# A six-stage decoder in which work of the coming stage is done inside the last head or group of the stage before it

### What does this kernel compute?

```python
x = x + _L0_attn_ref(_layernorm(x), ...)                 # Mamba-2 mixer
x = x + _L0_xattn_ref(_layernorm(x), ctx_4096, ctx_4096, mask_BxSxS2_ff1, wq, wk, wv, wo)
x = x + _L0_ffn_ref(_layernorm(x), weight_int8, scales, zeros, bias)
x = x + _L1_attn_ref(_layernorm(x), wq, wk, wv, wo)      # causal self-attention
x = x + _L1_xattn_ref(_layernorm(x), ctx_4096, mask_1x1xSxS2_ff0, Wq, Wk, Wv, Wo, q_norm_w, k_norm_w)
x = x + _L1_ffn_ref(_layernorm(x), q_packed, q_scales, q_zeros, delta_weight, bias)

# _L0_xattn_ref: 32 query heads and 8 key/value heads of 128
q, k, v = rope(query @ wq), rope(key @ wk), value @ wv
scores = einsum('bhgqd,bhkd->bhgqk', q, k) / sqrt(128)
out = softmax(where(mask, scores, -1e9)) @ v
return out @ wo

# _L0_ffn_ref
mn, mx = minimum(min(x, -1), 0), maximum(max(x, -1), 0)
scale = maximum((mx - mn) / 255, EPS)
zp = clip(-128 - round(mn / scale), -128, 127)
xq = (clip(round(x / scale) + zp, -128, 127) - zp) * scale
w_dq = (weight_int8 - zeros) * scales                    # by groups of columns
return xq @ w_dq.T + bias
```

### What does the change do?

The change holds buffers across stages and moves work over three boundaries. The context is loaded and transposed, its low parts are taken and the first head's query weights are split inside the last half-group of the Mamba stage, so that the block with the ct_ tiles is gone. Row statistics for the next stage are taken row by row as soon as a row of X is final, in the Mamba stage and in both cross-attentions. In the last head of the first cross-attention, VectorE also takes each row's smallest and largest value, and the weight of the first linear stage is loaded, dequantised, transposed and split there; that stage then starts with its rows. The quantisation grid is computed in two halves of four rows, one at the end of the cross-attention and one behind the first rows of the linear stage. In the first step behind the last projection of both cross-attentions (first_drained), TensorE computes the last scores ahead of the output projection that was due. What the diff below leaves out is the renaming of buffers to the held ones, semaphores, and the mirror images of the shown pieces on ScalarE.

```diff
--- before.py
+++ after.py
...
+        held = Held(nc, whole, B, KT, T, D)
+        mamba_layer(nc, t, X, ident, held)
+        cross_attention(nc, t, X, ident, held, layer=0)
+        quantised_linear(nc, t, X, ident, held, layer=0)
+        self_attention(nc, t, X, ident, held)
+        cross_attention(nc, t, X, ident, held, layer=1)
+        quantised_linear(nc, t, X, ident, held, layer=1, out=out)
...
+        self.ctx_hi, self.ctx_lo = (sb("held_" + n, [P, KT, T], F32R) for n in ("ctx_hi", "ctx_lo"))
+        self.wide_hi, self.wide_lo = (sb("held_" + n, [P, KT, D], F32R) for n in ("wide_hi", "wide_lo"))
+        self.raw_a = sb("held_raw_a", [P, KT, D])
+        self.raw_kv = sb("held_raw_kv", [P, 2, D])
+        self.mv = sb("held_mv", [P, B, 2])
+        self.rstd = sb("held_rstd", [P, B])
+        self.power = sb("held_power", [P, 1])
...
+    def take(self, dve, b):
+        row = self.stats[:, 6 * b:6 * b + 6]
+        self.nc.vector.bn_stats(row, self.X[:, b, :]).then_inc(self.stats_done, 1)
+        dve.wait_ge(self.stats_done, b + 1)
+        self.nc.vector.bn_aggr(self.held.mv[:, b, :], row).then_inc(self.mv_done, 1)
+    def factor(self, pool, b):
+        rstd = self.held.rstd[:, b:b + 1]
+        pool.wait_ge(self.mv_done, b + 1)
+        self.nc.gpsimd.tensor_scalar(rstd, self.held.mv[:, b, 1:2], 1.0, LN_EPS, ALU.mult, ALU.add).then_inc(self.pow_done, 1)
+        pool.wait_ge(self.pow_done, b + 1)
+        self.nc.gpsimd.tensor_tensor(rstd, rstd, self.held.power[:], ALU.pow).then_inc(self.rstd_done, 1)
...
+    def span(self, dve, cols):
+        vec, h = self.nc.vector, self.held
+        for extreme in (h.low[:, cols], h.high[:, cols]):
+            self.link(dve, vec.tensor_tensor(extreme, extreme, h.mv[:, cols, 0], ALU.subtract))
+            self.link(dve, vec.tensor_tensor(extreme, extreme, h.rstd[:, cols], ALU.mult))
+        self.link(dve, vec.tensor_scalar(h.low[:, cols], h.low[:, cols], 0.0, None, ALU.min))
+    def size(self, dve, cols):
+        vec, h = self.nc.vector, self.held
+        eps32 = float(np.finfo(np.float32).eps)
+        self.link(dve, vec.scalar_tensor_tensor(out=h.step[:, cols], in0=h.high[:, cols], scalar=0.0, in1=h.low[:, cols],
+                                                op0=ALU.max, op1=ALU.subtract))
+        self.link(dve, vec.tensor_scalar(h.step[:, cols], h.step[:, cols], 1.0 / (self.QMAX - self.QMIN), eps32, ALU.mult, ALU.max))
+        self.link(dve, vec.reciprocal(h.per_step[:, cols], h.step[:, cols]))
+        self.link(dve, vec.tensor_tensor(h.zero[:, cols], h.low[:, cols], h.per_step[:, cols], ALU.mult))
+    def bounds(self, dve, cols):
+        vec, h = self.nc.vector, self.held
+        zero = h.zero[:, cols]
+        self.link(dve, vec.tensor_scalar(zero, zero, self.ROUND, -self.ROUND, ALU.add, ALU.add))
+        self.link(dve, vec.tensor_scalar(zero, zero, -1.0, self.QMIN, ALU.mult, ALU.add))
+        self.link(dve, vec.tensor_scalar(zero, zero, self.QMIN, self.QMAX, ALU.max, ALU.min))
+        self.link(dve, vec.tensor_scalar(h.least[:, cols], zero, -1.0, self.ROUND + self.QMIN, ALU.mult, ALU.add))
+        self.link(dve, vec.tensor_scalar(h.most[:, cols], zero, -1.0, self.ROUND + self.QMAX, ALU.mult, ALU.add))
...
-                norm.factors(pool)
                 pool.wait_ge(s_in, 16 * N_IN)
-                if layer == 0:
-                    size = D // groups
-                    pool.wait_ge(s_deq, 1)
-                    nc.gpsimd.tensor_tensor(grouped(weight[:], size), grouped(weight[:], size),
-                                            per_group(zeros[:], size), ALU.subtract).then_inc(s_deq, 1)
-                    pool.wait_ge(s_deq, 2)
-                    nc.gpsimd.tensor_tensor(grouped(weight[:], size), grouped(weight[:], size),
-                                            per_group(scales[:], size), ALU.mult).then_inc(s_deq, 1)
...
-                norm.statistics(dve)
                 if layer == 0:
-                    grid()
+                    grid = Grid(nc, held, s_grid)
                     norm.row(dve, 0, s_plain)
                     for b in range(B):
                         if b + 1 < B:
                             norm.row(dve, b + 1, s_plain)
                         quantise_row(b)
+                        if b == 0:
+                            grid.span(dve, slice(B // 2, B))
                         if b == 1:
-                            split_weight()
+                            grid.size(dve, slice(B // 2, B))
+                        if b == 2:
+                            grid.bounds(dve, slice(B // 2, B))
...
-                turn_weight()
...
-        if layer == 0:
-            transpose_context(nc, t["ctx_4096"], ident, ctx_hi, ctx_lo, norm, lambda sp: load_qkv(sp, 0))
...
+        def last_row(i, s):
+            last = isinstance(i, int) and i + 1 == KVH // 2
+            return s - B if last and B <= s < PAIR else None
+        def next_weight(i, s):
+            last = isinstance(i, int) and i + 1 == KVH // 2
+            return s - B - 6 if layer == 0 and last and B + 6 <= s < B + 6 + KT else None
...
+                if layer == 0:
+                    sp.wait_ge(s_read, KVH * NW - made)
+                    sp.dma_start(held.raw_kv[:, 0].bitcast(I32).rearrange("p (c i) -> p c i", i=D // 4),
+                                 t["L0_ffn_weight_int8"].rearrange("(c p) i -> p c i", p=P)).then_inc(s_fin, 16)
+                    sp.dma_start(scales, t["L0_ffn_scales"].rearrange("(c p) g -> p c g", p=P)).then_inc(s_fin, 16)
+                    sp.dma_start(zeros, t["L0_ffn_zeros"].rearrange("(c p) g -> p c g", p=P)).then_inc(s_fin, 16)
+                    sp.wait_ge(s_fin, 48)
...
+                def turn_next_weight(c, n):
+                    pe.wait_ge(s_deq, 3)
+                    pe.wait_ge(s_qkT, min(n, N))
+                    if c >= 2:
+                        pe.wait_ge(s_flo, c - 1)
+                    for o in range(KT):
+                        last = nc.tensor.transpose(ps_T[:, c % 2, o * P:(o + 1) * P], raw_a[:, o, c * P:(c + 1) * P], ident[:])
+                    last.then_inc(s_fT, 1)
...
+                def first_drained():
+                    n = N
+                    turn(n - 1, KVH // 2 - 1, PAIR)
+                    scores(n - 1)
+                    turn_probs(n - 2)
+                    output(n - 3, KVH // 2 - 1, PAIR - 3)
+                    values(n - 2, PAIR - 2)
+                    if next_weight(KVH // 2 - 1, PAIR) is not None:
+                        turn_next_weight(next_weight(KVH // 2 - 1, PAIR), n)
...
+                    if next_weight(i, s + 2) == 0:
+                        act.wait_ge(s_fin, 48)
+                        nc.scalar.activation(raw_a[:], codes, ACT.Copy).then_inc(s_deq, 1)
...
+                    if next_weight(i, s + 1) == 0:
+                        dequantise()
+                    if last_row(i, s - 4) is not None:
+                        row_statistics.factor(pool, last_row(i, s - 4))
...
+                def final_row(n, b):
+                    dve.wait_ge(s_added, n + 1)
+                    row_statistics.take(dve, b)
+                    if layer == 0:
+                        nc.vector.tensor_reduce(held.low[:, b:b + 1], X[:, b, :], AX_X, ALU.min).then_inc(s_range, 1)
+                        nc.vector.tensor_reduce(held.high[:, b:b + 1], X[:, b, :], AX_X, ALU.max).then_inc(s_range, 1)
...
+                    if last_row(i, s - 3) is not None:
+                        final_row(n - 3, last_row(i, s - 3))
+                    if layer == 0 and isinstance(i, int) and i + 1 == KVH // 2 and s == PAIR + 1:
+                        dve.wait_ge(s_range, B)
+                        dve.wait_ge(row_statistics.rstd_done, B // 2)
+                        grid.span(dve, slice(0, B // 2))
+                        grid.size(dve, slice(0, B // 2))
+                        grid.bounds(dve, slice(0, B // 2))
...
+                def load_context(c):
+                    if c >= 4:
+                        sp.wait_ge(s_ctT, c - 3)
+                    sp.dma_start(ct_rows[c % 4], t["ctx_4096"][c]).then_inc(s_ct[c % 4], 16)
+                def load_next(b):
+                    if b == 3:
+                        sp.wait_ge(s_act, 2 * G * NT)
+                    if b < 5:
+                        for c in (2 * b - 6, 2 * b - 5):
+                            load_context(c)
+                    if b < 7:
+                        return
+                    sp.wait_ge(s_wT, G * NW)
+                    for dst, name, n in ((held.raw_a[:], "wq", D), (held.raw_kv[:, 0].rearrange("p (c d) -> p c d", d=P), "wk", P),
+                                         (held.raw_kv[:, 1].rearrange("p (c d) -> p c d", d=P), "wv", P)):
+                        sp.dma_start(dst, t["L0_xattn_" + name].rearrange("(c p) f -> p c f", p=P)[:, :, 0:n]).then_inc(s_rawq, 16)
...
+                def turn_context(b):
```

(88 more changed lines are left out.)

245 lines of the change are left out of this document (169 added, 76 removed).

### What does the profiler show before the change?

How to read it: one execution, slowest core, us unless ns; L and a number is a source line. 1 busy time by engine, 2 the same in 40 slices (tenths; PEclk the granted TensorE clock), 3 DMA queues, 4 the chain that set the end, 5 groups by cost and what they waited for, 6 DMA issues and landing times. The chain is left out here.

```text
span 3511.7 us, 60075 instructions
## 1 busy us (share of the span) xinstructions
PE 3248.0 (92%) x20044; PEld 2735.2 (78%) x20044; DVE 2436.7 (69%) x4298; ACT 1965.3 (56%) x4210; POOL 758.9 (22%) x805
## 2 busy tenths in 40 slices
PE   5799999999999999999699999996799799999995
PEld 4688878888877888888578888885577588888884
DVE  5577777777777777777667767777666466666665
ACT  5476767767676776767544444442466344444441
POOL 3112121211112121111223333322110122222221
PEclk8899999999999999999899999997899799999998
DMA  2211111011111101111110110000100100001101
GB/s 69 63 40 39 40 40 34 25 43 40 40 40 40 34 25 43 40 39 40 55 46 31 47 33 31 31 13 7 49 0 0 51 31 31 31 32 32 42 1 45
DMA packets 112297, 123.96 MB, mean 35 GB/s; under 512 B 10261, under 2 KB 68010, under 8 KB 111994
## 3 DMA queue, kind: packets, MB, share of 16 engines
q1 hardware_dynamic: 111994, 120.04, 11.0%
HBM read 113.72 MB, written 6.29 MB: 34 GB/s over the span
## 5 line engine op out<-in xcount | busy, mean ns | idle before, releaser
L2021 DVE SCALAR_TENSOR_TENSOR mb_conv<-mb_padded,mb_conv_w,mb_conv 128x512 f32<-128x512 f32 x480 | 372.8, 779 | 102.9 <-ACT mb_conv L1858 61.1
L1588 POOL TENSOR_TENSOR mb_squares<-mb_squares 128x256 f32<-128x256 f32 x128 | 136.5, 1066 | 1209.9 <-ACT mb_squares L1909 1209.9
L210 PE MATMUL mb_ps_x<-mb_h_hi,mb_wg_hi 128*128 128x256 f32 x1024 | 300.1, 293 | 12.5 <-ACT mb_gate L1888 12.5
L212 PE MATMUL mb_ps_x<-mb_h_hi,mb_wg_lo 128*128 128x256 f32 x1024 | 287.7, 281 | 0.0
L211 PE MATMUL mb_ps_x<-mb_h_lo,mb_wg_hi 128*128 128x256 f32 x1024 | 287.6, 281 | 0.0
L210 PE MATMUL mb_ps_x<-mb_h_hi,mb_wx_hi 128*128 128x512 f32 x640 | 267.5, 418 | 2.6 <-ACT mb_conv L1858 1.1
L802 ACT ACTIVATE xa_probs<-xa_masked,xa_negmax 128x128 f32<-128x128 f32 x512 | 199.5, 391 | 115.8 <-DVE xa_negmax L923 115.8
L795 ACT ACTIVATE xa_o_hi<-xa_ps_o 128x512 fp32r<-128x512 f32 x128 | 76.5, 598 | 329.5 <-PE xa_ps_o L212 329.5
L212 PE MATMUL mb_ps_x<-mb_h_hi,mb_wx_lo 128*128 128x512 f32 x640 | 254.6, 398 | 0.0
L211 PE MATMUL mb_ps_x<-mb_h_lo,mb_wx_hi 128*128 128x512 f32 x640 | 253.1, 395 | 0.0
L210 PE MATMUL xa_ps_qkv<-xa_wq_hi,xa_q_hi 128*128 128x512 f32 x512 | 204.4, 399 | 14.2 <-DVE xa_v_lo L885 7.9
(11 more groups left out here) (382 smaller groups left out, 9389.6 us busy)
## 6 DMA issues: line engine op xcount, KB each, us to landing
mb_raw_x<-L_attn_in_proj_w SPq DMA_DIRECT2D x80, 256.0 KB, 2.7
mb_raw_g<-L_attn_in_proj_w SPq DMA_DIRECT2D x64, 256.0 KB, 2.7
mb_raw_o<-L_attn_out_proj_w SPq DMA_DIRECT2D x64, 256.0 KB, 3.1
xa_raw_a<-L_xattn_wq SPq DMA_DIRECT2D x8, 1024.0 KB
xa_raw_a<-L_xattn_wo SPq DMA_DIRECT2D x8, 1024.0 KB, 5.1
xa_raw_a<-L_xattn_Wq SPq DMA_DIRECT2D x8, 1024.0 KB
xa_raw_a<-L_xattn_Wo SPq DMA_DIRECT2D x8, 1024.0 KB, 5.3
mb_segment<-mb_sum_rows SPq DMA_DIRECT2D x256, 8.0 KB
```

Of the source, the lines that this page charges most:

```text
L210: nc.tensor.matmul(dst, a_hi, b_hi, start=first, stop=False)
L212: return nc.tensor.matmul(dst, a_lo, b_hi, start=False, stop=last)
L1588: nc.gpsimd.tensor_tensor(squares[:, 0:2, :], squares[:, 0:2, :], squares[:, 2:4, :], ALU.add).then_inc(s_pair, 1)
L2021: nc.vector.scalar_tensor_tensor(out=conv[:, part, :], in0=padded[:, part, j:j + P], scalar=taps[j], in1=conv[:, part, :], op0=ALU.mult, o ...
```

### How fast was the old version?

| | |
|---|---|
| time, median of 3 runs | 3519.34 us (3515.56 to 3519.84) |
| profiled execution | 3513.51 us, span 3511.7 us |
| TensorE busy | 3248.0 us (92%) |
| VectorE busy | 2436.7 us (69%) |
| ScalarE busy | 1965.3 us (56%) |
| GpSimd busy | 758.9 us (22%) |

### What did the forecast say?

TensorE is busy 90% or more in the stage bodies, so only the boundaries, where it stands still, can gain. The terms 12 + 10 + 7 - 2 = 27 us gave 3492 us, range 3476 to 3506 us.

### What happened to the run time?

Faster: a run takes 0.7% less time than it did.

The changed kernel takes 3493.66 us, median of 4 runs (3493.24 to 3494.75), against 3519.59 us for the kernel before (3515.56 to 3521.64): 25.9 us less, ratio 0.993 with a 95% interval of 0.9919 to 0.9942. The profiled executions, 3511.7 and 3491.5 us in span, are 20.2 us apart.

What follows compares the result with a forecast made beforehand.

Steps and rivals of the forecast that it cites:

- Mamba to cross-attention: Boundary from Mamba to the first cross-attention: 25.7 us before the first projection shrink, 12 us gained after costs.
- The gap behind the moved work: Mamba to first cross-attention: barrier, first rows, their transposition and split stay, about 6 us.
- 4 us of VectorE's added work: Last Mamba sequences: VectorE gets about 9 us more, of which 4 us reach the end.
- 3.5 us at the stage's tail: Mamba tail: four context transpositions and a last row's statistics cost some 3.5 us.
- Cross-attention to first linear stage: Boundary from first cross-attention to first linear stage: 18.5 us fall to about 1.3 us, net gain 10 us.
- the 17 us that were forecast: Between the first cross-attention's last addition and the first normed row: 17 of 18.5 us go.
- The 4 us for the end: First cross-attention to linear: last row's statistics and extremes, half of the grid and the GpSimd factor cost 4 us.
- the price of the last head's steps: Last head, first cross-attention: statistics, aggregation, reductions and the weight's transpositions cost perhaps 3 us.
- VectorE's own added work, 2 us a step: Last head, first cross-attention: statistics, aggregation and two reductions take about 2 us of VectorE a step.
- Scores ahead: Step behind the last projection, both cross-attentions: most of the 4.35 us wait for the last probabilities goes, 7 us together.
- Cross-attention to second linear stage: Second linear stage: removing statistics gains nothing, as VectorE waits for DMA; last row on the tail costs about 2 us.
- The slower side that the prediction named: Last Mamba sequences and attention head: some 16 steps grow 2.5 us, 40 us against 27, 3532 us; slower 0.02.

### Why was the prediction right in time and in direction, and which of its terms were not?

The prediction gave 3492 us (3476 to 3506) and a gain of 27 us; measured were 3493.66 us and 25.9 us. The main cause is what it named: TensorE no longer stands still at two stage boundaries while weights and statistics are prepared, and the last scores no longer wait behind an output. With the first boundary put back in the changed kernel, the stretch around it is 10.6 us longer (8.7 us longer in the kernel before); with the second put back it is 3.5 us; and the order of the scores, changed alone in the kernel before, brings 8.5 us. But the total agrees with the forecast partly because errors cancel: one term came to a third of its size, and 4.9 us came from where nothing was predicted. Below, the 64 additions to X of a cross-attention are numbered 0 to 63.

1. *Mamba to cross-attention, predicted 12 us: 8.7 to 10.6 us.* The gap behind the moved work was forecast at about 6 us, and 5.9 us lie between the end of VectorE's last split (1749.30) and the first projection (1755.17); before, 25.7 us lay between the last addition to X and that projection. The cost was sized too small. The prediction let 4 us of VectorE's added work and 3.5 us at the stage's tail reach the end, 7.5 us. The last addition came 8.2 us later within the last group, in place of 4, and behind it stand its statistics, four context splits and a weight split, to 1749.30, 3.9 us in place of 3.5. VectorE was busy 38.2 us of the last 45.8 us of the Mamba stage (23.7 of 33.5 before), so of 14.5 us of added work only some 2 us fitted into its idle time. Two thirds of the delay were the row statistics: with them alone taken back the additions came 5.5 us earlier, and 8.2 us were lost again at the start of the next stage, a net 2.7 us.

2. *Cross-attention to first linear stage, predicted 10 us net: 3.5 us, the term that missed.* The gap fell by 15.3 us with the last row's own 2.1 us of statistics and extremes in it, so by the 17 us that were forecast. The 4 us for the end were about right too: 2.0 us ahead of the last addition, 2.1 us behind it, 0.8 us in the linear stage. The step that failed was the price of the last head's steps, 3 us in the prediction: additions 55 to 60 took 8.8 us more. 7.1 of them are one step, in which GpSimd dequantises the weight (two operations of 3.65 and 3.96 us): beside them a VectorE masking of 0.69 us took 3.77 us and a negation of 0.17 us took 2.77 us, so the probabilities were late, TensorE stood 5.4 us, and its granted clock was 0.50 for 6.5 us around the end of that wait. Without these two operations the stretch from addition 55 to the end of the linear stage fell by 7.0 us, the VectorE operations of masking and softmax had their usual times, and the clock stayed at 1.00. The prediction counted VectorE's own added work, 2 us a step, and that was cheap: with the dequantisation out, the step that had the stall lasted 9.79 us with all statistics and extremes in it, and additions 55 to 60 took 48.95 us, 1.6 us more than with the whole boundary put back. What GpSimd does to VectorE was in no term. That an operation with two SBUF inputs waits for the whole of a GpSimd operation that reads SBUF and started first, that one with a single SBUF input outside the two-port modes doesn't, and that a tensor_scalar, as the negation is, can enter such a mode and wait, is what the Trainium skill states in "SBUF — State Buffer", section "Who interferes with whom". By that rule the trace agrees: the masking that reads PSUM kept 0.68 us and the reduction 0.69 us beside the same GpSimd work.

3. *Scores ahead, predicted 7 us: 8.5 us alone (10.1 us by the marks).* The prediction read the wait of 4.35 us for the last probabilities and expected most of it twice. With the order alone changed, two such waits of 8.2 us together in the first cross-attention became one of 0.7 us and one of 3.5 us for the transposed queries. It left out TensorE's clock: the granted clock of this stretch rose from 0.82 to 0.92, and the same matmuls took 15.9 us, not 18.5. So 5.9 us went in the first cross-attention and 4.1 us in the second. Inside the changed kernel the second shows 2.9 us, and again it is the clock, 0.92 where the order alone had 1.00, with 15.9 us of matmuls for 14.5. The statistics aren't the reason, since taking them out changed the stretch by only 0.1 us. Nor is the length of the wait alone: ahead of the last scores it is 2.74 us in the changed kernel and 2.73 us with the order alone. Why the clock fell behind one and not behind the other stays open.

4. *Cross-attention to second linear stage, predicted to lose 2 us: 2.0 us lost.* The stage waits for its DMA, and statistics of 5.5 us had fitted into that wait. With them taken out of the stage the wait grew from 4.3 to 11.8 us. The GpSimd factor and the statistics of the last row now stand ahead of the barrier, so the DMA was issued 2.9 us behind the last addition's end, where it had been 0.95 us. Putting the statistics back made the kernel 2.5 us faster, and the issue came 1.9 us earlier again; the rest of the 3.2 us by which the gap shrank is a DMA that took 8.6 us in place of 9.8.

5. *Not in the prediction:* the second cross-attention's steps up to addition 60 take 4.9 us less. Its code on TensorE is unchanged but for the names of its buffers; 2.2 us of it are one stall at a loop's turn (below), and the rest is a slightly denser flow of matmuls. It is in all five variants of the changed kernel and not in the kernel before with the scores ahead, so it belongs to the changed program, with its other placement of buffers and instructions; which of the two was not tried. Without it the predicted terms come to about 20 us as measured.

The slower side that the prediction named (VectorE and short DMA loads making every step of the last sequences and of the last head longer by 2.5 us) did not come. In the last group of the Mamba stage one of the seven intervals between additions grew by 2.7 us and four grew by 1.0 to 1.7 us; in the last head, up to addition 60, only the step with the dequantisation grew by more than 1.0 us.

### What carries over to other kernels?

Before work moves into the last steps of a stage, list what each engine does to its neighbour there, not only whether it has room: GpSimd had 7 to 10 us of idle time in each of the last head's steps, and 7.7 us of SBUF work in one of them still cost the kernel 7.0 us, because VectorE's short operations on the chain to TensorE waited for it. A start that waits for a DMA hides what stands beside it, so taking work out of it gains nothing and may lose; a start that waits for computed work, like the weight and the statistics of the first linear stage, gives back its time (15.4 us here), less what the moved work costs where it goes (11.9 us here). In a pipeline that drains, put the work of the last item ahead of what is only due for an earlier one; here that alone brought 8.5 us.

### What did the runs show that was not expected?

VectorE stood still for a GpSimd operation even with a negation of 128 x 4 values, 0.17 us of work that took 2.77 us. The same shows where the first cross-attention starts: its normalising rows take 0.55 us, and two of them 1.49 us beside GpSimd's splitting of the key and value weights (two operations of 1.45 us). With the first boundary put back, where VectorE does that splitting ahead of the rows, all four first rows take 0.54 us. The changed kernel's timeline:

```profile
1751.02 0.54 DVE L211 TENSOR_SCALAR xa_probs<-X,held_mv,held_rstd 128x512 f32<-128x512 f32 x1
...
1751.24 2.86 POOL L966 TENSOR_TENSOR xa_wkv_lo<-held_raw_kv,xa_wkv_hi 128x512 fp32r<-128x512 f32 x2 [4.00 <-ACT xa_wkv_hi L844]
...
1751.48 1.49 DVE L211 TENSOR_SCALAR xa_scaled<-X,held_mv,held_rstd 128x512 f32<-128x512 f32 x1
```

TensorE can stand still with nothing to wait for that the profile shows. In the second cross-attention, between additions 28 and 29, it did so for 4.67 us before and 2.42 us after, where the loop over the middle heads jumps back (timelines, before and after):

```profile
3104.79 0.79 PE L210 MATMUL xa_ps_qkv<-xa_wq_hi,xa_q_hi 128*128 128x512 f32 x1 [4.67 <-issue]
```

```profile
3086.67 0.76 PE L258 MATMUL xa_ps_qkv<-held_wide_hi,xa_q_hi 128*128 128x512 f32 x1 [2.42 <-issue]
```

In the kernel before with only the scores ahead it was 4.60 us, and in the five variants of the changed kernel 2.0 to 2.5 us; at the same jump of the first cross-attention all eight profiles show 1.1 to 2.8 us. Why it is shorter in the changed program stays open. So does the spread of Mamba's untouched part: up to the first output addition of its last group it took between 1698.2 and 1704.7 us in eight profiles, a spread of 6.5 us, which is more than most single effects here, and the reason why the stretches were compared and not only the totals.
